# Frequency attention: order of the first batch, of the value blocks and of the loads

### What is the reference?

```python
x = x + jnp.tanh(g_xattn[1]) * _L1_xattn_ref(_layernorm(x, axis=-1), ctx_1024, ...)

def _freq_cross_attn(query, key_value, gamma, beta, Wqr, bqr, ...):
    qn = (query - mu) / jnp.sqrt(var + EPS) * gamma + beta
    qf = jnp.fft.rfft(qn, axis=1, norm='ortho')
    kvf = jnp.fft.rfft(key_value, axis=1, norm='ortho')
    Qr, Qi = proj(qf.real, Wqr, bqr), proj(qf.imag, Wqi, bqi)
    Kr, Ki = proj(kvf.real, Wkr, bkr), proj(kvf.imag, Wki, bki)
    Vr, Vi = proj(kvf.real, Wvr, bvr), proj(kvf.imag, Wvi, bvi)
    # split into heads
    scores = (einsum('blhd,bmhd->bhlm', Qr, Kr) + einsum('blhd,bmhd->bhlm', Qi, Ki)) * scale
    w = jax.nn.softmax(scores, axis=-1)
    out_r = einsum('bhlm,bmhd->blhd', w, Vr)
    out_i = einsum('bhlm,bmhd->blhd', w, Vi)
    out_time = jnp.fft.irfft(complex(out_r, out_i), n=Lq, axis=1, norm='ortho')
    return out_time @ Wo.T
```

### Which lines change?

- The loads are split: SyncE issues the context, `f77`, one small table that holds all bias columns and the head mask, then `fwd_odd`, `fwd_even` and the rest; ScalarE's queue issues the four K and V weights. Each is waited for by its own semaphore.
- The eight K and V projections go to eight half banks, two to a bank, instead of two banks by turns; ScalarE copies them after it has normalised batch 0.
- The fold makes the difference first, and the transform does its odd part first.
- The 12 value transposes of each batch move from ahead of the queries to behind the scores of tiles 0, 1, 3 and 4 of the first batch, into the banks that the transform and the projections share. The second half of `vbd` is made there too.

```diff
             @block.sync
-                sp.dma_start(ctx[:, :, :], io.ctx...).then_inc(s.small_loaded, 16)
-                sp.dma_start(f77[:, :], io.fourier_context).then_inc(s.small_loaded, 16)
-                sp.dma_start(hm[:, :], io.head_mask).then_inc(s.small_loaded, 16)
-                for n, a in bias.items():
-                    sp.dma_start(a[:, :], io[f"L1_xattn_{n}_cols"]).then_inc(s.small_loaded, 16)
-                for n in ("Wkr", "Wki", "Wvr", "Wvi"):
-                    sp.dma_start(w[n][:, :, :], ...).then_inc(s.kv_loaded, 16)
+                sp.dma_start(ctx[:, :, :], io.ctx...).then_inc(s.ctx_loaded, 16)
+                sp.dma_start(f77[:, :], io.fourier_context).then_inc(s.ctx_loaded, 16)
+                sp.dma_start(cols[:, :], io.L1_xattn_small).then_inc(s.small_loaded, 16)
+                sp.dma_start(fwd_odd[:, :, :], io.fourier_odd).then_inc(s.fwd_loaded, 16)
                 sp.dma_start(fwd_even[:, :, :], io.fourier_even).then_inc(s.fwd_loaded, 16)
-                sp.dma_start(fwd_odd[:, :, :], io.fourier_odd).then_inc(s.fwd_loaded, 16)
...
             @block.vector
                 fold_halves(0)
                 fold_quarters(0)
-                dve.wait_ge(s.kv_ready, 8)
+                dve.wait_ge(s.kv_ready, 4)
                 # kbd
-                for bp in range(B // NP):
-                    # vbd of batches 2*bp and 2*bp + 1
+                dve.wait_ge(s.kv_ready, 8)
+                value_blocks(0)
...
                     if live:
                         result(b, 2)
                         shift(b, 3)
+                    if b == 0:
+                        value_blocks(1)
...
                     if live:
                         sums(b, 3)
...
             @block.tensor
-                            ins = nc.tensor.matmul(pbank[m][:, 0:B * KF], ...)
+                            ins = nc.tensor.matmul(kv_bank(n * DC + m), ...)
...
                 for i in range(6):
                     dft(0, i)
-                for b in range(B):
-                    # 12 transposes of vbd into sbank, in three groups
                 pe.wait_ge(s.q_loaded, 32)
                 for i in range(4):
                     query(0, 0, i)
-                pe.wait_ge(s.vrow_ready, 3 * B)
                 for b in range(B + 1):
                         scores(b, 0)
+                        if b == 0:
+                            turn_values(0)
                         for i in range(4):
                             query(b, 1, i)
                         turn(b, 0)
...
                         scores(b, 1)
+                        if b == 0:
+                            turn_values(1)
...
                         scores(b, 3)
+                        if b == 0:
+                            turn_values(2)
...
                         scores(b, 4)
+                        if b == 0:
+                            turn_values(3)
...
             @block.scalar
+                act.dma_start(w["Wkr"]...).then_inc(s.k_loaded, 16)   # and Wki, Wvr, Wvi
                 # kvf copies
+                act.wait_ge(s.norm_ready, 1)
+                for j in range(TB):
+                    norm(0, j)
+                act.wait_ge(s.small_loaded, 16)
                 act.wait_ge(s.bias_ready, 1)
                 for i in range(8):
-                    act.wait_ge(s.kv_ps, i + 1)
+                    act.wait_ge(s.kv_ps, 2 * (i // 2) + 2)
                     # copy to kt, vt
-                act.wait_ge(s.norm_ready, 1)
-                for j in range(TB):
-                    norm(0, j)
                 for i in range(6):
                     copy_f(0, i)
-                # vrow copies of all four batches
                 for i in range(4):
                     copy_q(0, 0, i)
+                copy_v(0)
                 for j in range(TB):
                     norm(1, j)
                 for b in range(B):
...
                     copy_p(b, 0)
+                    if b == 0:
+                        copy_v(1)
                     exps(b, 1)
...
+                    if b == 0:
+                        copy_v(2)
                     exps(b, 3)
...
                     copy_p(b, 3)
+                    if b == 0:
+                        copy_v(3)
                     exps(b, 4)
```

More of the change, by code:

```diff
@@ L153, in norm_range @@
     c.link(nc.vector.scalar_tensor_tensor(shift, mean, -0.5, rstd, ALU.mult, ALU.mult))
+L1_COLS = ("bqr", "bqi", "bkr", "bki", "bvr", "bvi", "gamma", "beta")
 def norm_vector(nc, dve, sh, s):
     c = Chain(dve, s.norm_step)
-    norm_range(nc, c, sh, 0, T)
+    st = sh.stats[:, :].rearrange("p (t s) -> p t s", s=6)
+    me, mo, qe, qo = st[:, :, 1], st[:, :, 4], st[:, :, 2], st[:, :, 5]
+    a, v = sh.norm_a[:, :], sh.var[:, :]
+    nc.vector.tensor_tensor(v, qe, qo, ALU.add)
+    c.link(nc.vector.tensor_tensor(a, me, mo, ALU.subtract))
+    nc.vector.tensor_tensor(sh.mean[:, :], me, mo, ALU.add)
+    c.link(nc.vector.scalar_tensor_tensor(a, a, D / 4.0, a, ALU.mult, ALU.mult))
+    c.link(nc.vector.tensor_tensor(v, v, a, ALU.add))
+    c.link(nc.vector.tensor_scalar(sh.vare[:, :], v, 1.0 / D, EPS, ALU.mult, ALU.add))
+    inverse_root(nc, c, sh.rstd[:, :], sh.vare[:, :], a)
+    c.link(nc.vector.scalar_tensor_tensor(sh.shift[:, :], sh.mean[:, :], -0.5, sh.rstd[:, :], ALU.mult, ALU.mult))
     return c
@@ L1149, in stage_l1_xattn @@
     LW = 2 * KF
-    CUT = [(2 * N0, 0), (2 * N2, N0), (2 * N1, NE)]
+    CUT = [(2 * N1, NE), (2 * N0, 0), (2 * N2, N0)]
     HALF = [(0, NE), (NE, NFQ)]
@@ L1156, in stage_l1_xattn @@
         w = {n: s.sb(n, [P, DC, D]) for n in ("Wkr", "Wki", "Wvr", "Wvi", "Wqr", "Wqi", "Wo")}
-        bias = {n: s.sb(n, [P, DC]) for n in ("bqr", "bqi", "bkr", "bki", "bvr", "bvi", "gamma", "beta")}
+        cols = s.sb("cols", [P, len(L1_COLS) * DC + HH])
+        bias = {n: cols[:, k * DC:(k + 1) * DC] for k, n in enumerate(L1_COLS)}
+        hm = cols[:, len(L1_COLS) * DC:]
         fwd_even = s.sb("fwd_even", [P, QT, 2 * NE])
@@ L1163, in stage_l1_xattn @@
         ctx = s.sb("ctx", [SK, B, D])
-        hm, hm4 = s.sb("hm", [P, HH]), s.sb("hm4", [P, RH])
+        hm4 = s.sb("hm4", [P, RH])
         kvf = s.sb("kvf", [P, DC, B * 2 * KF])
@@ L1186, in stage_l1_xattn @@
         gbank = [s.ps(f"gbank{k}", [P, 512]) for k in range(GB)]
-        for n in ["small_loaded", "kv_loaded", "fwd_loaded", "q_loaded", "inv_loaded", "wo_loaded", "bias_ready", "kvf_ps", "kvf_ready", "kv_ps",
+        for n in ["small_loaded", "ctx_loaded", "k_loaded", "v_loaded", "fwd_loaded", "q_loaded", "inv_loaded", "wo_loaded", "bias_ready", "kvf_ps", "kvf_ready", "kv_ps",
                   "kv_ready", "hm4_ready", "kbd_ready", "vbd_ready", "vt_ps", "vrow_ready", "norm_ready", "xn_ready", "halves_ready",
@@ L1202, in group @@
             r = []
-            for name, n in (("dft", 6), ("q1", 4), ("q2", 4), ("it", 4), ("out", TB)):
+            for name, n in (("dft", 6), ("q1", 4), ("q2", 4), ("vt", 3), ("it", 4), ("out", TB)):
                 r += [(name, b, i) for i in range(n)]
@@ L1208, in stage_l1_xattn @@
         for b in range(B + 1):
+            if b == 0:
+                ORDER += [("vt", 0, k) for k in range(3)]
             if b < B:
                 ORDER += [("q2", b, i) for i in range(4)]
+            if b == 0:
+                ORDER += [("vt", 1, k) for k in range(3)]
             if b:
@@ L1214, in stage_l1_xattn @@
                 ORDER += [("dft", b + 1, i) for i in range(2)]
+            if b == 0:
+                ORDER += [("vt", v, k) for v in (2, 3) for k in range(3)]
             if b:
@@ L1234, in emptied @@
                 return s.q_ready, b * 8 + 4 + i + 1
+            if name == "vt":
+                return s.vrow_ready, b * 3 + i + 1
             if name == "it":
@@ L1244, in _ @@
             def _(sp):
-                sp.dma_start(ctx[:, :, :], io.ctx.rearrange("b k d -> k b d")).then_inc(s.small_loaded, 16)
-                sp.dma_start(f77[:, :], io.fourier_context).then_inc(s.small_loaded, 16)
-                sp.dma_start(hm[:, :], io.head_mask).then_inc(s.small_loaded, 16)
-                for n, a in bias.items():
-                    sp.dma_start(a[:, :], io[f"L1_xattn_{n}_cols"]).then_inc(s.small_loaded, 16)
-                for n in ("Wkr", "Wki", "Wvr", "Wvi"):
-                    sp.dma_start(w[n][:, :, :], weight_view(io[f"L1_xattn_{n}_T"])).then_inc(s.kv_loaded, 16)
+                sp.dma_start(ctx[:, :, :], io.ctx.rearrange("b k d -> k b d")).then_inc(s.ctx_loaded, 16)
+                sp.dma_start(f77[:, :], io.fourier_context).then_inc(s.ctx_loaded, 16)
+                sp.dma_start(cols[:, :], io.L1_xattn_small).then_inc(s.small_loaded, 16)
+                sp.dma_start(fwd_odd[:, :, :], io.fourier_odd).then_inc(s.fwd_loaded, 16)
                 sp.dma_start(fwd_even[:, :, :], io.fourier_even).then_inc(s.fwd_loaded, 16)
-                sp.dma_start(fwd_odd[:, :, :], io.fourier_odd).then_inc(s.fwd_loaded, 16)
                 for n in ("Wqr", "Wqi"):
```

(84 more changed lines are left out.)

2 lines of the change are left out of this document (removed).

### What does the profiler show before the change?

How to read it: one execution, slowest core, us unless ns; L and a number is a source line. 1 busy time by engine, 2 the same in 40 slices (tenths; PEclk the granted TensorE clock), 3 DMA queues, 4 the chain that set the end, 5 groups by cost and what they waited for, 6 DMA issues and landing times. The chain is left out here.

```text
span 1988.7 us, 30162 instructions
## 1 busy us (share of the span) xinstructions
PE 1665.2 (84%) x10213; PEld 1281.5 (64%) x10213; DVE 1147.6 (58%) x2495; ACT 886.7 (45%) x1809; POOL 321.3 (16%) x359
## 2 busy tenths in 40 slices
PE   6894678885789997789997669999953999969998
PEld 4452345555567665588886659999942888854446
DVE  5664567774445556789886653322246889852115
ACT  2333567664433221256663245555543566623223
POOL 0000000000000002211110055555552111001110
PEclk9897799998889998899998569999986999989999
DMA  5001000003000000100001912222252000010002
GB/s 150 1 1 43 0 0 1 1 0 114 1 1 1 1 1 9 29 1 1 2 2 53 389 54 73 73 70 73 73 163 67 1 1 1 1 46 0 1 0 85
DMA packets 64798, 78.80 MB, mean 40 GB/s; under 512 B 15131, under 2 KB 54607, under 8 KB 64271
## 3 DMA queue, kind: packets, MB, share of 16 engines
q1 hardware_dynamic: 46711, 49.20, 7.5%
q0 software_dynamic: 7584, 20.72, 3.2%
q10 hardware_dynamic: 10360, 7.01, 1.1%
HBM read 58.17 MB, written 18.74 MB: 39 GB/s over the span
## 5 line engine op out<-in xcount | busy, mean ns | idle before, releaser
L2778 PEld LDWEIGHTS moe_bank<-moe_xt,moe_w1e 128*128 128x128 f32 x1264 | 155.1, 194 | 5.8 <-DVE moe_xt L2636 1.9
L2778 PE MATMUL moe_bank<-moe_xt,moe_w1e 128*128 128x128 f32 x1264 | 155.8, 277 | 1.1 <-DVE moe_xt L2636 1.1
L2788 PE MATMUL moe_bank<-moe_w,moe_xin 128*128 x632 | 149.4, 380 | 0.0
L2839 ACT ACTIVATE moe_xin<-moe_bank,moe_b 128x128 f32<-128x128 f32 x316 | 90.5, 368 | 124.3 <-PE moe_bank L2778 124.2
L376 PE MATMUL l0f_hb<-l0f_xt,l0f_w 128*128 128x512 f32 x256 | 125.2, 620 | 5.6 <-DVE l0f_a L307 3.8
L1078 POOL TENSOR_TENSOR all_x<-all_x,l1f_bias 128x256 f32 x32 | 23.1, 724 | 648.1 <-DVE l1f_xn L190 648.1
L2788 PEld LDWEIGHTS moe_bank<-moe_w,moe_xin 128*128 128x128 f32 x632 | 114.1, 190 | 12.2
L195 DVE BATCH_NORM_STATS2 all_stats<-all_x 128x6 f32<-128x256 f32 (+1 forms) x256 | 104.1, 422 | 8.4
L2645 DVE TENSOR_TENSOR moe_y<-moe_bank,moe_b2r 128x256 f32<-128x256 f32 x79 | 33.6, 425 | 118.4 <-PE moe_bank L2788 118.4
L2705 POOL DMA_INDIRECT moe_results<-moe_y,moe_row x79 | 78.0, 988 | 125.2 <-DVE moe_y L2645 121.9
L2636 DVE COPY moe_xt<-moe_bank 128x256 f32<-128x256 f32 x79 | 33.6, 425 | 107.0 <-PE moe_bank L2766 107.0
(11 more groups left out here) (468 smaller groups left out, 3796.7 us busy)
## 6 DMA issues: line engine op xcount, KB each, us to landing
moe_w<-in_L_ffn_W SPq DMA_DIRECT2D x32, 512.0 KB
moe_w<-moe_results SPq DMA_DIRECT2D x16, 512.0 KB, 8.9
all_x<-in_x SPq DMA_DIRECT2D x4, 1024.0 KB, 14.1
out_x<-all_x SPq DMA_DIRECT2D x8, 512.0 KB, 2.9
l0f_w<-in_L_ffn_w_T SPq DMA_DIRECT2D x2, 1024.0 KB
moe_inputs<-moe_xin ACTq DMA_DIRECT2D x16, 128.0 KB, 5.6
moe_inputs<-moe_w1e ACTq DMA_DIRECT2D x16, 128.0 KB, 5.2
moe_b2r<-in_L_ffn_b SPq DMA_DIRECT2D x1, 2048.0 KB, 11.6
```

The lines of the kernel that those rows point to most:

```text
L2778: ins = nc.tensor.matmul(out, w1e[:, at:at + P], xt[:, u, c * P:(c + 1) * P], start=(c == 0), stop=(c == DC - 1))
L2788: ins = nc.tensor.matmul(bank[4 + u][:, 0:D], ht[:, u, c * P:(c + 1) * P], w2[:, ds(e * (HC * D) + c * D, D)], start=(c == 0), stop=(c == ...
L2839: ins = nc.scalar.activation(ht[:, u, m * P:(m + 1) * P], bank[1 + u][:, m * P:(m + 1) * P], ACT.Gelu, bias=b1[:, ds(e * HC + m, 1)])
```

### How long did it take before?

| | before |
|---|---|
| median of 3 runs | 1993.62 us (1989.13 to 1999.72) |
| the profiled execution's own time | 1990.66 us |
| its span | 1988.7 us |
| TensorE matmul busy | 1665.2 us (84%) |
| VectorE busy | 1147.6 us (58%) |
| ScalarE busy | 886.7 us (45%) |
| mean granted TensorE clock | 0.92 |

### Did it help?

The kernel needs nearly the same time, 0.41% less.

The changed kernel takes 1986.43 us (median of 8 runs, 1979.33 to 1988.09) against 1993.24 us for the kernel before (8 runs beside it): ratio 0.9959, 95% interval 0.9947 to 0.9971, so 0.3 to 0.5% faster. The ratio is taken over all runs and is not the quotient of the two medians, which lie 6.8 us (0.34%) apart. The prediction was 1983.0 us.

A forecast was written before the change was run, and what follows sets the result against it. A chain through ScalarE's late normalising, no full engine, bounds the head: first scores 21.5 us earlier, 11.3 back in batch 0, net 10, 1993.6 to 1983.4, perhaps one more by the clock; predicted 1983.0 us, range 1977 to 1990.

The forecast's parts named there:

- What bounds the head: Head of the frequency attention: no engine is full; ScalarE copies eight projections and normalises only at 492.80, VectorE ready at 482.6.
- The first scores 21.5 us earlier: Head: normalising from 482.6, transforms to about 500.4, first scores near 506 instead of 527.58, some 21.5 us earlier.
- The projections of keys and values: Head, TensorE: issued earlier and with no bank to wait for, they should end near 488.5.
- The clock term: Ahead of the transform: TensorE no longer idles 7.7 us there, so the clock may give one more microsecond.
- What the earlier loads bring: Head: ctx no longer waits behind ten small loads, so TensorE's projections are issued earlier and end near 488.5.
- Batch 0 gives back 11.3 us: Batch 0, latency bound: first exponentials slip 3.8 us, tile 3 costs 5, the other two sets 0.7 and 1.8.
- The rebuild of value blocks at tile 3: Batch 0, tile 3: second value blocks (2.97 us), transposes and copies stand between shift and exponentials, costing 5 us.
- The strongest way to be slower: Batch 0: waits idle TensorE at each tile, the clock falls, matmuls pay twice, 24 us or more return: 1996; slower 0.04.
- The value work as a whole: Head and batch 0: removal counted within the 21.5 us earlier first scores, cost within the 11.3 us given back.

### Why was the prediction right in direction and too large in size?

The forecast was 1983.0 us, some 10 us below the kernel before; the medians show 6.8 us. It held a gain of over 0.5% for a little likelier (0.52) than a change within 0.5% (0.44), and the gain came out at 0.41% (0.29 to 0.53).

The main cause of the gain: ScalarE normalises the first batch ahead of the copies of the K and V projections, and with that order alone put back the kernel took 1994.31 us against 1994.91 for the kernel before, so nothing of the gain was left. That run shows that the gain needs this order. No run has the order without the other changes: in the kernel before the third projection waits for ScalarE's copy of the first, as the projections used two banks by turns, so the eight half banks belong to it.

The gain is small because, in the traces, the stage's head became 21.0 us shorter, batch 0 15.4 us longer (70.6 us against 55.2) and batches 1 to 3 1.5 us longer. Batch 0 now holds the value work, which accounts for 11.5 of the 15.4 us, and the odd part of the next transform ahead of tile 2's values.

- *What bounds the head.* The prediction said that a chain sets it, in which VectorE's scale and shift are ready long before ScalarE gets to them. Right: normalising came 8.8 us sooner, the transform 9.2 us.
- *The first scores 21.5 us earlier.* Measured 21.0 in the traces, but by errors that cancel in part. The projections of keys and values were to end 13.8 us after the stage's start and ended at 16.3. The forecast gave no sum for the 13.8. In the kernel before 11.0 us passed from TensorE's first matmul to the end of the projections, which would leave 2.8 us for the first matmul; it came at 5.3. Nor did the free banks save time: it was still 11 us to the transform, with a granted clock of 0.63 over the projections against 0.73 before. In return the transform took 10.5 us instead of 11.8, at a granted clock of 1.00, as no idle stretch stands ahead of it, and the queries 5.1 instead of 5.6. The prediction had put the clock term apart, at one microsecond; it was 1.3. So the size of this term was right partly by luck.
- *What the earlier loads bring.* TensorE's first matmul no longer waits for ten small loads, and came 5.3 instead of 6.8 us after the stage's start: 1.5 us. It did not come at 2.8 because the context itself landed later. Before, the DMA engines moved 133 and 210 GB/s in the second and third microsecond of the stage, about the 0.34 MB of the context and its table, and 5 GB/s in the fourth, while TensorE waited for the small loads. Now they still moved 310 GB/s in the fourth, the context together with the K and V weights. No run has the new loads without the weights beside them, so this is read from the rows alone. With loads, banks and the value work as changed and ScalarE's order as before, the transform started 22.9 us after the stage's start, so 6.6 of the 9.2 us were undone. The Trainium skill, DMA: Bandwidth & Descriptors, "Issuing engines are not separate DMA queues", says that issuing from several engines saves only the time to issue, as all transfers share the same 16 engines. The traces agree: the two weights for V took 8.4 and 10.2 us to land beside the tables, 3.7 and 4.1 us before; the first was issued 5.4 us sooner after the stage's start and landed only 0.7 us sooner, at 9.3 against 10.0 us, and the second 0.7 us later.
- *Batch 0 gives back 11.3 us.* This is the step that failed: 15.4 us came back, 4.1 more. What the prediction priced, the value work inside batch 0, it priced well in sum. Against the kernel with the value work put back ahead of batch 0, tiles 0 to 4 took 3.57, 0.54, 0.55, 6.05 and 0.81 us more, 11.5 in all, where 3.8, 0.7, nothing, 5 and 1.8 were forecast. What it left out are the 3.9 us that batch 0 keeps even with the value work gone from it. The largest part, 2.7 us, is in tile 2: the prediction saw the odd transform first only in the head, where it helps, and not that the same order holds for the transform of batch 1 that stands ahead of tile 2's values. With the even parts first, tile 2 fell from 14.53 to 11.77 us (11.29 before), and tile 4, where the long group then stood again, grew from 17.55 to 19.22. The 1.8 us of tiles 0 and 1 come with a lower granted clock (0.94 and 0.68 against 1.00 and 0.76 before); their cause is open.
- *The rebuild of value blocks at tile 3.* VectorE makes the second set of value blocks between the shift and the exponentials. The mechanism was right and is the largest term of what came back (6.1 us, 5 forecast). With the blocks of all four batches made in the head, tile 3 fell from 15.68 to 9.63 us and the kernel took 1981.45 us, ratio 0.9925 against 0.9959.
- *The strongest way to be slower* was that TensorE idles at each tile and pays twice for its matmuls. It happened in part: the granted clock of batch 0 fell from 0.81 to 0.73, and the twelve transposes of tile 3 took 2.91 us against 1.57. The Trainium skill, TensorE: Matmul & The Clock Gate, "What's actually happening", says that the clock has two levels, 1.2 and 2.4 GHz. The rows agree: the odd group (four float32 matmuls, eight records in the profile) takes 3.60 us at 1.00, and 6.47 us right after an idle stretch, when the granted clock was 0.55. The 0.55 is a mean over both levels: 0.50 up to 502.80 us in that trace, and 0.93 over the 0.7 us behind it. But the clock does not set the length of batch 0: with the rebuild gone it was granted 0.79 and took 64.1 us, and in two kernels that keep the rebuild, the one with the even parts first and the one with the late normalising, it was granted 0.78 and took 69.4 and 68.3 us.
- *The value work as a whole.* The prediction counted its removal within the 21.5 us and its cost within the 11.3, and never set the two against each other. With it put back ahead of batch 0 the first scores came 9.0 us later and batch 0 was 11.5 us shorter: the move cost the stage 2.5 us in the trace, and the time showed no difference (ratio 0.9949, 0.9930 to 0.9967). So the early normalising is the gain, and the move of the value work, as it was made, is not.

Batches 1 to 3 gave back a further 1.5 us in the trace (176.4 us against 174.9), which the prediction had at nothing without a reason. Most of it is in batch 2, and it is gone in batch 2 with the even parts first; as the times of those two kernels agree, it is not settled.

### What carries over to other kernels?

A chain that is shortened in a prologue is worth what the next latency-bound stretch does not take back; count the moved work there at every place where an engine that issues in order must finish it ahead of the next link, and at the lower clock if a wait stands in front of it, as for the transposes of tile 3 (2.91 us against 1.57). Work to be hidden must have its inputs ready before it comes up: the same transposes cost 6.1 us at tile 3 while their blocks were being rebuilt there, and nothing at that tile (9.63 us against 9.62 before) once the blocks were made ahead. Ready inputs are not enough where other work waits behind: at tile 0 the blocks were there, and the copies still pushed the normalising and cost 3.6 us. When a change alters the order of a helper that runs for every batch, follow the order through a later batch too, not only through the place for which it was made.

### What did the runs show of the hardware that was not expected?

Transposes of 128x128 float32 follow the clock like other matmuls: twelve took 1.57 us in a stretch granted 1.00 and 2.91 us in one granted 0.50. With the four K and V weights issued on a second queue in the same microseconds, TensorE's wait for the context and its table ended only 5.3 us after the stage's start, although they were issued first on theirs and the DMA engines moved 340 GB/s on average over the head (220 GB/s before, over a longer stretch). Before, their bytes had moved by 3.0 us, going by the DMA rows. That the weights held them up is likely, but no run takes the weights away.
